# Working out two edge lists inside the stage that counts edges, in place of two stages after it

## The chip, the cores and the metric

The kernel runs on one core of a Trainium2 chip. The metric is the time of one execution on the device in microseconds (us), median of several executions; lower is better. The engines are TensorE (PE; its weight loads are PEld), VectorE (DVE), ScalarE (ACT), GpSimd (POOL) and SyncE (SP, which here only issues transfers). Each engine works through its own list of instructions in order and waits on semaphores for the others.

## The reference

Four graph layers run one after the other over 3125 nodes of 256 features and 50000 edges (`src`, `dst`, `edge_weight`), each with a residual and a normalisation:

```python
edge_index = jnp.stack([src, dst])
x = _layernorm(x + _L0_gnn_ref(x, edge_index, ...))               # GIN, 3 layers: sums over h[src] by dst, then two products
x = _layernorm(x + _L1_gnn_ref(x, edge_index, ...))               # attention over src and dst, 8 heads, softmax by dst
x = _layernorm(x + _L2_gnn_ref(x, edge_index, ...))               # deep GIN, 3 layers, 512 wide
x = _layernorm(x + _L3_gnn_ref(x, edge_index, edge_weight, ...))  # attention with the edge weight, 4 heads, sums by src
```

Nothing of this is changed. What is changed is how the kernel prepares the edges before the first layer.

## The kernel before

Edges are padded to 50176, that is 392 chunks of 128 (`CHUNKS`, `P`). Nodes are padded to 3200, 25 tiles (`TILES`) of 128. The kernel runs stage after stage, each in an `nc.Block()` of its own with a lane of code per engine; a stage ends when all its engines are done, and `sem.clear()` then clears its semaphores behind a barrier. The first stages are these.

`setup` loads the edges as columns (`srcf`, `dstf`, and `keyf`, the key src * 3200 + dst) and fills the DRAM tables.

`build_counts` builds a table in DRAM (`counts`) that says how often each pair of nodes occurs. It goes over 49 groups (`CGROUPS`) of 8 chunks (`CRING`), with two sets of buffers (h = 0, 1). For each group SP loads the rows of keys, broadcast to all partitions. VectorE runs `pairs` (L318 to L333): the keys (L322), eight comparisons of 1024 keys with a column of 128 keys (L328), and the part of them that is earlier in the same chunk (L332). TensorE sums those comparisons (`sums`, L357 to L366). VectorE runs `index` (L335 to L344), which turns the sums into values and addresses. GpSimd runs `add` (L377 to L385): eight indirect DMAs ("scatters" below, L383) that add 128 values each into `counts`. The order that matters stands in a few waits:

```python
dve.wait_ge(s_sc[h], 16 * (CRING * turn + 1))          # L337, index of group n: the scatters of group n - 2 have landed
dve.wait_ge(s_sum, n + 1)                              # L338: TensorE has summed group n
pool.wait_ge(s_idx[h], turn + 1)                       # L378, add of group n: index of group n is done
pool.wait_ge(s_sc[1 - h], 16 * (CRING * (turn + h) + 1))  # L380: the scatters of group n - 1 have landed
```

On VectorE `pairs` of group n + 1 stands ahead of `index` of group n.

`sort_edges` runs twice after that, as two stages: once for the list by dst (`s1`), once for the list by src (`s3`). It gives each edge its place in a list that is ordered by tile of nodes. Per edge column it works out the tile (L420 to L429), writes one-hot rows of the tile (L433, four pieces of 98 chunks), has TensorE count the edges of each chunk and tile (L487, 28 blocks of 14 chunks, `SORTC`) while ScalarE copies the counts to SBUF (L479), runs one running sum over all 9800 counts (L447), adds where each tile starts (L457), has TensorE work out the rank of each edge within its chunk (L492, 28 blocks), and picks from rank plus base the edge's own tile (L463, L465, L466 per block). The last lines (L468 to L473) make the address. The records of the edges go to `rec1` and `rec3` (L444).

`gin` is the next stage. It loads the counts (`gin_c`, L554), makes its tables on VectorE (L498, L499), and issues the scatters of the first list on GpSimd (L636); the second list is scattered in a later stage.

Of the kernel before, what the change touches and what calls it, by code (L numbers as in the profile page):

```python
# [10 lines left out]

# [58 lines left out]
SORTC = 14  # L70
PARTS = 3
# [61 lines left out]
def gnn_kernel(nc, A, out):  # L133
# [150 lines left out]

def build_counts(nc, A, T, K, PS):

# [4 lines left out]
    s_taken = sem("bc_taken")  # L291
    s_one, s_same, s_sum = sem("bc_one"), sem("bc_same"), sem("bc_sums")
    GC = CRING * P
    srow = A["src_row"].rearrange("(g n) -> g n", n=GC)
    drow = A["dst_row"].rearrange("(g n) -> g n", n=GC)
    with nc.sbuf_tensor("rows", [P, 2, 2, GC], I32) as R, nc.sbuf_tensor("keyrow", [P, 2, GC], F32) as KR, \
# [4 lines left out]
            nc.Block() as block:  # L301
        @block.sync
        def _(sp):
            def load(n, h, turn):
                sp.wait_ge(s_rfree[h], turn + 1)
                sp.dma_start(R[:, h, 0, :], row_bc(srow[bass.ds(n, 1), :].rearrange("a n -> (a n)"))).then_inc(s_row[h], 16)
                sp.dma_start(R[:, h, 1, :], row_bc(drow[bass.ds(n, 1), :].rearrange("a n -> (a n)"))).then_inc(s_row[h], 16)
            in_turn(sp, load, CGROUPS)

        @block.vector  # L310
        def _(dve):
# [4 lines left out]
            ch.reset()  # L316

            def pairs(n, h, turn):  # L318

                dve.wait_ge(s_row[h], 32 * (turn + 1))  # L320
                dve.sem_inc(s_taken, 1)
                ch.run(dve.scalar_tensor_tensor(out=KR[:, h, :], in0=R[:, h, 0, :], scalar=float(NP), in1=R[:, h, 1, :],  # L322
                                                op0=ALU.mult, op1=ALU.add))
                ch.run(dve.tensor_copy(KC[:, h, :], K["keyf"][:, bass.ds(n * CRING, CRING)]))
# [10 lines left out]
            def index(n, h, turn):  # L335
# [3 lines left out]
                dve.sem_inc(s_taken, 1)  # L339
# [6 lines left out]
            pairs(0, 0, 0)  # L346
            ch.reset()
            with dve.Fori(0, CGROUPS // 2) as it:
                for h in range(2):
                    pairs(2 * it + h + 1, 1 - h, it + h)  # L350
                    index(2 * it + h, h, it)
                ch.reset()
            index(CGROUPS - 1, 0, CGROUPS // 2)

        @block.tensor
        def _(pe):
            def sums(n, h, turn):  # L357
# [9 lines left out]
            in_turn(pe, sums, CGROUPS)  # L367
# [21 lines left out]
    sem.clear()  # L389


def sort_edges(nc, A, K, PS, name, keyf, otherf, width, shift, slots, addr, rec):

    sem = Semaphores(nc)
    n_ = lambda x: sem(f"{name}_{x}")
    s_self, s_ew, s_one, s_tot, s_evac, s_rank, s_placed = (n_(x) for x in ("self", "ew", "onehot", "totals", "evac", "rank", "placed"))
    ALL = TILES * CHUNKS
    N = CHUNKS // SORTC
    W = SORTC * TILES
    with nc.sbuf_tensor(f"{name}_h", [P, TILES, CHUNKS], F32) as H, nc.sbuf_tensor(f"{name}_g", [P, 1 + ALL], F32) as G, \  # L400
            nc.sbuf_tensor(f"{name}_oh", [P, CHUNKS, TILES], BF16) as OH, nc.sbuf_tensor(f"{name}_i", [P, CHUNKS], I32) as I, \
            nc.sbuf_tensor(f"{name}_tf", [P, CHUNKS], F32) as TF, nc.sbuf_tensor(f"{name}_lf", [P, CHUNKS], F32) as LF, \
            nc.sbuf_tensor(f"{name}_m", [P, 2, SORTC, TILES], F32) as M, nc.sbuf_tensor(f"{name}_pos", [P, CHUNKS], F32) as POS, \
            nc.sbuf_tensor(f"{name}_t", [P, 6, 1 + TILES], F32) as S, nc.sbuf_tensor(f"{name}_ti", [P, 2, TILES], I32) as SI, \
            nc.sbuf_tensor(f"{name}_ew", [P, CHUNKS], F32) as EW, nc.sbuf_tensor(f"{name}_of", [P, CHUNKS], F32) as OF, nc.sbuf_tensor(f"{name}_z", [P, 1], F32) as Z, nc.Block() as block:
        G3 = G[:, 0:ALL].rearrange("p (t c) -> p t c", t=TILES)
        GT = G[:, 0:ALL + 1:CHUNKS]
        bank = lambda n: PS[n % 8 // 2][:, n % 2 * 512:n % 2 * 512 + W].rearrange("p (c t) -> p c t", c=SORTC)

        @block.sync  # L410
        def _(sp):
            sp.dma_start(EW[:, :], A["ew_col"]).then_inc(s_ew, 16)

        @block.vector
        def _(dve):
            ch = Chain(dve, s_self)
            ch.run(dve.memset(Z[:, :], 0.0))
            ch.run(dve.memset(G[:, 0:1], 0.0))
            ch.run(dve.memset(S[:, :, 0:1], 0.0))
            ch(dve.tensor_scalar(I[:, :], keyf[:, :], 1.0 / width, None, ALU.mult))  # L420
            ch(dve.tensor_copy(TF[:, :], I[:, :]))
            ch(dve.scalar_tensor_tensor(out=LF[:, :], in0=TF[:, :], scalar=-float(width), in1=keyf[:, :], op0=ALU.mult, op1=ALU.add))
            ch(dve.tensor_scalar(POS[:, :], LF[:, :], 0.0, None, ALU.is_lt))
            ch.run(dve.tensor_tensor(TF[:, :], TF[:, :], POS[:, :], ALU.subtract))
            ch(dve.scalar_tensor_tensor(out=LF[:, :], in0=POS[:, :], scalar=float(width), in1=LF[:, :], op0=ALU.mult, op1=ALU.add))
            ch(dve.tensor_scalar(POS[:, :], LF[:, :], float(width), None, ALU.is_ge))
            ch.run(dve.tensor_tensor(TF[:, :], TF[:, :], POS[:, :], ALU.add))
            ch(dve.scalar_tensor_tensor(out=LF[:, :], in0=POS[:, :], scalar=-float(width), in1=LF[:, :], op0=ALU.mult, op1=ALU.add))
            ch(dve.tensor_scalar(TF[:, :], TF[:, :], float(TILES - 1), None, ALU.min))  # L429
            B = CHUNKS // 4  # L430
            for b in range(4):
                c = slice(b * B, (b + 1) * B)
                dve.tensor_tensor(OH[:, c, :], TF[:, c].unsqueeze(2).broadcast_to([P, B, TILES]),  # L433
                                  K["io25"][:, :].unsqueeze(1).broadcast_to([P, B, TILES]), ALU.is_equal).then_inc(s_one, 1)
            if width < P:
                ch(dve.tensor_scalar(POS[:, :], keyf[:, :], float(NODES), None, ALU.is_lt))
                ch(dve.scalar_tensor_tensor(out=LF[:, :], in0=LF[:, :], scalar=1.0, in1=POS[:, :], op0=ALU.add, op1=ALU.mult))
                ch(dve.tensor_scalar(LF[:, :], LF[:, :], 1.0, None, ALU.subtract))
                ch(dve.tensor_tensor(OF[:, :], otherf[:, :], POS[:, :], ALU.mult))
            else:  # L440
                ch(dve.tensor_copy(OF[:, :], otherf[:, :]))
            dve.wait_ge(s_ew, 16)
            for w, x in enumerate((OF, TF, LF, EW)):
                ch.run(dve.tensor_copy(rec[:, :, w], x[:, :]))  # L444

            dve.wait_ge(s_evac, N)
            ch(dve.tensor_tensor_scan(out=G[:, 1:], data0=H[:, :, :].rearrange("p t c -> p (t c)"),  # L447
                                      data1=Z[:, :].broadcast_to([P, ALL]), initial=0.0, op0=ALU.add, op1=ALU.max))
            ch(dve.tensor_tensor(S[:, 0, 1:], GT[:, 1:], GT[:, 0:TILES], ALU.subtract))
            ch(dve.tensor_scalar(SI[:, 0, :], S[:, 0, 1:], float(2 ** shift - 1), None, ALU.add))  # L450
            ch(dve.tensor_scalar(SI[:, 1, :], SI[:, 0, :], shift, None, ALU.logical_shift_right))
            ch(dve.tensor_copy(S[:, 1, 1:], SI[:, 1, :]))
            ch(dve.tensor_tensor_scan(out=S[:, 2, 1:], data0=S[:, 1, 1:], data1=Z[:, :].broadcast_to([P, TILES]),
                                      initial=0.0, op0=ALU.add, op1=ALU.max))
            ch(dve.scalar_tensor_tensor(out=S[:, 3, 1:], in0=S[:, 2, 0:TILES], scalar=float(2 ** shift), in1=GT[:, 0:TILES],
                                        op0=ALU.mult, op1=ALU.subtract))
            ch(dve.tensor_tensor(H[:, :, :], G3, S[:, 3, 1:].unsqueeze(2).broadcast_to([P, TILES, CHUNKS]), ALU.add))  # L457

            for n in range(N):
                c = slice(n * SORTC, (n + 1) * SORTC)  # L460
                m = M[:, n % 2, :, :]
                dve.wait_ge(s_rank, n + 1)
# [1899 lines left out]
```

## Time and profile before

| what | value |
|---|---|
| median of 3 runs | 6232.01 us (6228.51 to 6235.62) |
| the profiled execution, its own time | 6233.08 us |
| the profiled execution, its span | 6231.3 us |
| granted TensorE clock, mean over the span | 0.854 of full speed |
| busy share of the span | PE 58%, PEld 42%, DVE 55%, POOL 43%, ACT 26% |

The span runs from the first to the last instruction of the profiled execution; its own time is 1.78 us longer, and 1.07 us above the median. Busy shares are means over all stages, and the stages have different limits, so the stages around the change are read one by one.

### The profile page before, as it was taken

The numbers are of one execution on the slowest core, as the hardware profiler recorded it, in microseconds if no ns is written. First come the engines' busy times: TensorE is split into PE (matmuls) and PEld (weight loads), VectorE is DVE, ScalarE is ACT, GpSimd is POOL, SyncE is SP. The second block draws the span as 40 slices with busy tenths as digits, with TensorE's granted clock in tenths as the row PEclk, the third lists the DMA queues.
The fourth block names the chain that finished last, engine by engine and source line by source line (L and its number), as shares of the span: only waits on it lengthen the run. The fifth ranks groups of instructions, "written<-read, shape, count | busy, mean of one in ns | idle before, by whom it ended". The sixth has DMA issues, their size and how long they took to land. (4 is left out here: it accounts for less than half of the span.)

```text
span 6231.3 us, 89476 instructions
## 1 busy us (share of the span) xinstructions
PE 3625.1 (58%) x24239; PEld 2594.5 (42%) x24240; DVE 3425.8 (55%) x5579; ACT 1642.9 (26%) x6997; POOL 2666.0 (43%) x2394
## 2 busy tenths in 40 slices
PE   1111111399975111127777799999997756775773
PEld 1111110176653111126666466666665544553331
DVE  3444436734341999977776343222123249997665
ACT  0000001110012111138885100000002239996442
POOL 3777771275650000037774055223330027776662
PEclk9999999699987555569998899999999978887776
DMA  6333320143323111137775133122211248884333
GB/s 221 61 61 61 61 34 2 43 120 96 108 61 143 26 32 26 32 97 214 217 216 120 65 122 126 49 70 88 70 60 32 75 138 264 278 277 145 117 117 107
DMA packets 467073, 662.00 MB, mean 106 GB/s; under 512 B 198808, under 2 KB 352217, under 8 KB 465932
## 3 DMA queue, kind: packets, MB, share of 16 engines
q0 software_dynamic: 170448, 302.99, 19.3%
q1 hardware_dynamic: 208236, 321.35, 15.8%
q10 hardware_dynamic: 88272, 36.21, 2.2%
q8 instruction: 59, 0.97, 0.1%
q14 instruction: 58, 0.48, 0.0%
HBM read 573.81 MB, written 86.31 MB: 106 GB/s over the span
## 5 line engine op out<-in xcount | busy, mean ns | idle before, releaser
L1127 POOL DMA_INDIRECT ge_g<-gat_src,ge_ix x444 | 477.4, 1075 | 1044.6 <-PEq L1234 902.3
L383 POOL DMA_INDIRECT counts<-val,idx x392 | 646.8, 1650 | 233.6 <-issue 129.9
L568 PE MATMUL ps<-dc_c,dg_tab 128*128 128x384 f16 x2500 | 689.5, 329 | 8.3 <-DMA dc_c<-counts 8.3
L1029 DVE CUSTOM_DVE_ANT_0 gm_junk<-gm_ab,gm_mask 128x3200 bf16<-128x3200 f32 x200 | 684.5, 3486 | 0.0
L569 PE MATMUL ps<-dc_c,dg_tab 128*128 128x256 f16 x2500 | 684.2, 275 | 0.0
L362 PE MATMUL ps<-ones,same 128*128 128x1 bf16 x3136 | 124.6, 165 | 763.3 <-DVEq L333 763.3
L1443 POOL DMA_INDIRECT list<-rec,addr x392 | 389.3, 993 | 413.1 <-POOLq L125 224.7
L1256 PE MATMUL ps<-ge_m,ge_s 128*128 128x260 f32 x1776 | 465.6, 425 | 141.1 <-ACT ge_m L1227 129.4
L2068 ACT ACTIVATE as_j<-as_y 128x129 f32<-128x129 f32 x1664 | 492.8, 298 | 42.6 <-DVE as_y L2041 40.7
L2089 PE MATMUL ps<-ae_rt,as_st 128*128 x2496 | 385.6, 324 | 179.7 <-DVE as_y L2034 125.9
L636 POOL DMA_INDIRECT list<-rec,addr x392 | 414.2, 1057 | 132.1 <-issue 132.1
L1256 PEld LDWEIGHTS ps<-ge_m,ge_s 128*128 128x128 f32 x1776 | 371.1, 213 | 212.2 <-DVE gat_sums L1172 138.5
L1227 ACT ACTIVATE ge_m<-ge_g,ge_m 128x64 f32<-128x64 f32 x1776 | 432.0, 333 | 9.1
L362 PEld LDWEIGHTS ps<-ones,same 128*128 128x128 bf16 x3136 | 110.3, 104 | 766.9 <-DVEq L333 766.9
L2273 PE MATMUL ps<-aw_m,aw_s 128*128 128x260 f32 x832 | 331.7, 523 | 168.0 <-ACT aw_m L2259 83.8
L1004 PE MATMUL ps<-ident,gm_c 128*128 128x128 f16 x625 | 70.6, 311 | 602.1 <-DMA gm_c<-counts 602.1
L2089 PEld LDWEIGHTS ps<-ae_rt,as_st 128*128 128x128 bf16 x2496 | 282.2, 113 | 283.1 <-issue 198.5
L2170 POOL DMA_INDIRECT aw_f<-att_ft,ae_ix x312 | 296.2, 949 | 167.1 <-DVE aw_m L2193 92.9
L2012 POOL DMA_INDIRECT as_c<-att_sc,ae_ix x312 | 305.9, 980 | 98.2 <-issue 72.9
L1524 ACT ACTIVATE dg_st<-ps 128x384 f32<-128x384 f32 x100 | 38.3, 434 | 1106.8 <-PE ps L1385 1105.6
L1468 DVE TENSOR_TENSOR dc_zt<-ps,dg_st 128x384 f32<-128x384 f32 x100 | 44.4, 485 | 507.4 <-PE ps L569 482.2
L568 PEld LDWEIGHTS ps<-dc_c,dg_tab 128*128 128x128 f16 x2500 | 246.6, 99 | 173.5 <-issue 15.3
(322 smaller groups left out, 7868.0 us busy)
## 6 DMA issues: line engine op xcount, KB each, us to landing
gin_c<-counts SPq DMA_DIRECT2D x75, 800.0 KB
dc_c<-counts SPq DMA_DIRECT2D x75, 800.0 KB, 4.6
rows<-src_row SPq DMA_DIRECT2D x49, 512.0 KB, 4.2
rows<-dst_row SPq DMA_DIRECT2D x49, 512.0 KB, 5.2
counts<-zeros SPq DMA_DIRECT2D x25, 800.0 KB
gm_c<-counts ACTq DMA_DIRECT2D x25, 800.0 KB, 4.8
tab<-dc_hl POOLq DMA_DIRECT2D x12, 1280.0 KB
dg_tab<-tab ACTq DMA_DIRECT2D x12, 1280.0 KB
```

The source lines that it names most:

```text
L383: pool.indirect_dma_start(out=T["counts"], out_offset=bass.IndirectOffsetOnAxis(ap=IX[:, h, k:k + 1], axis=0), in_=VA[:, h, k:k + 1], in_o ...
L568: pe.matmul(ps[:, 0:HALF], w, C[:, q, s % ST, 0:HALF], start=first, stop=end, skip_group_check=True)
L569: m = pe.matmul(ps[:, 512:512 + REST], w, C[:, q, s % ST, HALF:SW], start=first, stop=end, skip_group_check=True)
L636: pool.indirect_dma_start(out=T["list1"], out_offset=bass.IndirectOffsetOnAxis(ap=K["addr1"][:, c:c + 1], axis=0), in_=K["rec1"][:, c, :], ...
L1029: done.append(ch.run(dve.tensor_tensor_reduce(out=J[:, q % 2, :], in0=AB[:, q, :], in1=MK[:, h, :], scale=1.0, scalar=-FAR, op0=ALU.subtra ...
L1127: pool.indirect_dma_start(out=G[:, n % 2, k, :], out_offset=None, in_=T["gat_src"], in_offset=bass.IndirectOffsetOnAxis(ap=IX[:, c:c + 1], ...
L1227: act.activation(o[:, q * HID:(q + 1) * HID], x[:, q * HID:(q + 1) * HID], ACT.Copy, scale=M[:, h, k, 1, GB + q:GB + q + 1]).then_inc(s_ma, 1)
L1256: m = pe.matmul(PS[q][:, 512 * b:512 * b + GB + HB], S[:, h, k, :], M[:, h, k, b, :], start=k % 2 == 0, stop=k % 2 == 1)
L1443: pool.indirect_dma_start(out=T["list3"], out_offset=bass.IndirectOffsetOnAxis(ap=K["addr3"][:, c:c + 1], axis=0), in_=K["rec3"][:, c, :], ...
L2068: act.activation(J[:, k % 2, q, :], Y[:, k % RING, q * ATT:(q + 1) * ATT], ACT.Copy, accum_out=E[:, h, k * PH + q:k * PH + q + 1]).then_in ...
L2089: m = pe.matmul(o, S[:, h, k, :], RT[:, j, bass.ds(tiles[k], 1), u].rearrange("p a w -> p (a w)"), start=j == 0, stop=j == PARTS - 1)
L2273: pe.matmul(PS[k][:, 512 * h:512 * h + PW], S[:, h, k, :], M[:, h, k, :], start=True, stop=True).then_inc(s_mg, 1)
```

## The change

The two stages `sort_edges` go. Their work moves into `build_counts`. On VectorE a generator (`placing`) holds the work of one list cut in pieces; the two lists follow each other, and `next(lists, None)` runs one piece before each group's `index` and one after it. A list has 41 pieces: 3 for the tiles, 4 for the one-hot rows, 1 for the records, 14 for the ranks (two blocks each), 1 for the totals, 8 for the running sum, 8 for the bases (49 chunks each), 2 for the addresses. The loop over groups on VectorE is written out (it was a hardware loop over two groups). On TensorE four blocks follow each of seven groups (from group 4 and from group 25, `LISTED`); per block it makes the counts, adds them to a total and makes the ranks. ScalarE copies the counts. The rank of an edge is now picked straight from PSUM, and its base is picked apart from it, from the running sum, which is done in place with its start value read from the element before.

```diff
-                sort_edges(nc, A, K, PS, "s1", K["dstf"], K["srcf"], P, 8, SLOT1, K["addr1"], K["rec1"])
-                sort_edges(nc, A, K, PS, "s3", K["srcf"], K["dstf"], TN, 7, SLOTS, K["addr3"], K["rec3"])
...
+LISTED = (4, 25)
...
+def placing(dve, K, W, L, job, keyf, otherf, width, shift, slots, addr, rec):
...
+    for b in range(4):
+        c = slice(b * B, (b + 1) * B)
+        dve.tensor_tensor(OH[:, c, :], TF[:, c].unsqueeze(2).broadcast_to([P, B, TILES]),
+                          K["io25"][:, :].unsqueeze(1).broadcast_to([P, B, TILES]), ALU.is_equal).then_inc(L["onehot"], 1)
+        yield
...
+    for n in range(SBLOCKS):
...
+        dve.wait_ge(L["product"], first + n + 1)
+        ch(dve.tensor_tensor(m, rank(n), OH[:, c, :], ALU.mult))
+        dve.sem_inc(L["taken"], 1)
+        ch.run(dve.tensor_reduce(POS[:, c], m, AX.X, ALU.add))
+        if n % 2:
+            ch.sync()
+            yield
...
+    for q in range(8):
+        a = q * Q
+        x = H[:, 1 + a:1 + a + Q]
+        ch(dve.tensor_tensor_scan(out=x, data0=x, data1=Z[:, :].broadcast_to([P, Q]), initial=H[:, a:a + 1], op0=ALU.add, op1=ALU.max))
+        yield
+    for q in range(8):
+        c = slice(q * 49, (q + 1) * 49)
+        ch(dve.tensor_tensor(M[:, :, :], G3[:, :, c].rearrange("p t c -> p c t"), OH[:, c, :], ALU.mult))
+        ch(dve.tensor_reduce(BASE[:, c], M[:, :, :], AX.X, ALU.add))
...
+            sp.dma_start(EW[:, :], A["ew_col"]).then_inc(L["ew"], 16)
             in_turn(sp, load, CGROUPS)
...
-            with dve.Fori(0, CGROUPS // 2) as it:
-                for h in range(2):
-                    pairs(2 * it + h + 1, 1 - h, it + h)
-                    index(2 * it + h, h, it)
-                ch.reset()
-            index(CGROUPS - 1, 0, CGROUPS // 2)
+            pairs(0)
+            for n in range(CGROUPS):
+                if n + 1 < CGROUPS:
+                    pairs(n + 1)
+                next(lists, None)
+                index(n)
+                next(lists, None)
+                if n % 2:
+                    ch.reset()
+            for _ in lists:
+                pass
...
+            def ranks(job, n):
+                b = job * SBLOCKS + n
+                if b >= 2:
+                    pe.wait_ge(L["evac"], b - 1)
+                    pe.wait_ge(L["taken"], b - 1)
+                some = OH[:, n * SORTC:(n + 1) * SORTC, :]
+                pe.matmul(every(n), K["onesb"][:, :], some, start=True, stop=True)
+                pe.matmul(W["total"], K["onesb"][:, :], some, start=n == 0, stop=n == SBLOCKS - 1, skip_group_check=True)
+                pe.matmul(W["rank"](n), K["late"][:, :], some, start=True, stop=True).then_inc(L["product"], 1)
```

## Rows read from the trace of the kernel before

**Rows 1.** Busy time by stage: stretch, length, each engine's busy us (instructions), clock, DMA.
```profile
74.80:974.80 900.00, 138.49 (x4900) 134.49 (x4900) 398.08 (x735) 0.00 (x0) 647.79 (x394) 1.00 0.34 57
974.80:1205.50 230.70, 44.53 (x112) 12.51 (x112) 201.22 (x244) 37.02 (x57) 0.00 (x0) 0.79 0.01 2
```

**Rows 2.** POOL in order of time, one group of eight scatters: start us, us.
```profile
504.88 1.54 POOL L383 DMA_INDIRECT counts<-val,idx  x1 [2.17 <-DMA counts<-val,idx]
...
518.62 1.54 POOL L383 DMA_INDIRECT counts<-val,idx  x1 [0.30 <-issue]
522.35 1.54 POOL L383 DMA_INDIRECT counts<-val,idx  x1 [2.19 <-DMA counts<-val,idx]
```

**Rows 3.** DVE in order of time, the same group.
```profile
504.38 0.17 DVE L340 CAST val<-ps 128x8 f16<-128x8 f32 x1 [8.64 <-DMA counts<-val,idx]
...
504.66 0.17 DVE L343 TENSOR_TENSOR idx<-tmp,kcol 128x8 int32<-128x8 f32 x1
505.17 1.22 DVE L322 SCALAR_TENSOR_TENSOR keyrow<-rows 128x1024 f32<-128x1024 int32 x1 [0.35 <-DVE idx L343]
...
506.63 5.78 DVE L328 TENSOR_SCALAR same<-keyrow,kcol 128x1024 bf16<-128x1024 f32 x8
...
512.51 0.69 DVE L332 TENSOR_TENSOR own<-same,late 128x1024 bf16<-128x1024 bf16 x1
```

**Rows 4.** Waits of the counting stage: who waited for whom, us, times, longest.
```profile
DVE val L340 <- DMA counts<-val,idx: 404.0, 46, 16.2
POOL counts L383 <- DMA counts<-val,idx: 103.7, 47, 2.3
```

**Rows 5.** All engines in order of time, at the two ends of the removed stages.
```profile
954.66 1.54 POOL L383 DMA_INDIRECT counts<-val,idx  x1 [0.30 <-issue]
974.80 0.33 SPq L412 DMA_DIRECT2D s_ew<-ew_col  x1
974.94 0.36 DVE L420 TENSOR_SCALAR s_i<-dstf 128x392 int32<-128x392 f32 x1
...
1205.95 0.39 SPq L554 DMA_DIRECT2D gin_c<-counts  x1
```

**Rows 6.** Groups by line in the removed stages: count, busy us, mean ns, idle before.
```profile
L463 DVE TENSOR_TENSOR s_m<-ps,s_h 128x350 f32<-128x350 f32 x56 | 42.9, 766 | 0.1
L447 DVE TENSOR_TENSOR_SCAN s_g<-s_h,s_z 128x9800 f32<-128x9800 f32 x2 | 41.1, 20575 | 15.8 <-ACT s_h L479 15.8
...
L465 DVE TENSOR_TENSOR s_m<-s_m,s_oh 128x350 f32<-128x350 f32 x56 | 29.3, 524 | 8.6 <-DVE s_m L463 1.3
L466 DVE TENSOR_REDUCE s_pos<-s_m 128x14 f32<-128x350 f32 x56 | 29.0, 518 | 1.9
L433 DVE TENSOR_TENSOR s_oh<-s_tf,io 128x2450 bf16<-128x2450 f32 x8 | 21.1, 2707 | 0.1
...
L424 DVE TENSOR_TENSOR s_tf<-s_tf,s_pos 128x392 f32<-128x392 f32 x2 | 1.1, 568 | 0.1
```

**Rows 7.** DVE and POOL in order of time, where the second counting group's keys are made.
```profile
107.69 1.22 DVE L322 SCALAR_TENSOR_TENSOR keyrow<-rows 128x1024 f32<-128x1024 int32 x1 [0.88 <-DVE idx L343]
...
107.81 2.84 POOL L383 DMA_INDIRECT counts<-val,idx  x1 [0.30 <-issue]
```

**Rows 8.** DVE and POOL in order of time in gin: scatters of the first list.
```profile
1285.87 1.49 DVE L654 TENSOR_TENSOR gin_hb<-gin_h,gin_rows 128x1280 f32<-128x1280 f32 x1 [0.25 <-DVE gin_own L647]
...
1286.05 2.15 POOL L636 DMA_INDIRECT list<-rec,addr  x1 [0.30 <-issue]
1300.18 1.49 DVE L498 CAST gin_next<-gin_r 128x1280 f32 x1 [0.16 <-DVE gin_h L670]
1301.16 0.96 POOL L636 DMA_INDIRECT list<-rec,addr  x1 [0.30 <-issue]
1622.05 0.98 POOL L636 DMA_INDIRECT list<-rec,addr  x1 [0.30 <-issue]
1622.24 1.49 DVE L667 TENSOR_TENSOR gin_r<-gin_r,gin_rows 128x1280 f32<-128x1280 f32 x1
```

More of the change, by code:

```diff
@@ L12 @@
+import itertools
 import concourse.bass as bass
@@ L70 @@
 SORTC = 14
+SBLOCKS = CHUNKS // SORTC
+LISTED = (4, 25)
 PARTS = 3
@@ L290, in build_counts @@
     s_rfree, s_sc = [sem("bc_rfree0"), sem("bc_rfree1")], [sem("bc_scat0"), sem("bc_scat1")]
-    s_taken = sem("bc_taken")
     s_one, s_same, s_sum = sem("bc_one"), sem("bc_same"), sem("bc_sums")
+    L = {x: sem("pl_" + x) for x in ("ew", "onehot", "product", "taken", "evac", "done")}
+    L["self"] = [sem("pl_self0"), sem("pl_self1")]
     GC = CRING * P
+    W25 = SORTC * TILES
     srow = A["src_row"].rearrange("(g n) -> g n", n=GC)
@@ L300, in build_counts @@
             nc.sbuf_tensor("idx", [P, 2, CRING], I32) as IX, nc.sbuf_tensor("val", [P, 2, CRING], F16) as VA, \
-            nc.Block() as block:
+            nc.sbuf_tensor("pl_h", [P, 1 + TILES * CHUNKS], F32) as H, nc.sbuf_tensor("pl_oh", [P, CHUNKS, TILES], BF16) as OH, \
+            nc.sbuf_tensor("pl_m", [P, 49, TILES], F32) as M, nc.sbuf_tensor("pl_z", [P, 1], F32) as Z, \
+            nc.sbuf_tensor("pl_i", [P, CHUNKS], I32) as I, nc.sbuf_tensor("pl_v", [P, 6, CHUNKS], F32) as V, \
+            nc.sbuf_tensor("pl_s", [P, 3, TILES], F32) as SM, nc.sbuf_tensor("pl_si", [P, 2, TILES], I32) as SI, nc.Block() as block:
+        TF, LF, OF, POS, BASE, EW = (V[:, n, :] for n in range(6))
+        place = lambda b: b[:, 0:W25].rearrange("p (c t) -> p c t", c=SORTC)
+        every = lambda n: place(PS[2 + n % 2][:, 0:512])
+        W = {"H": H, "OH": OH, "M": M, "Z": Z, "I": I, "TF": TF, "LF": LF, "OF": OF, "POS": POS, "BASE": BASE, "EW": EW, "S": SM, "SI": SI,
+             "total": place(PS[0][:, 512:]), "rank": lambda n: place(PS[2 + n % 2][:, 512:])}
         @block.sync
@@ L315, in _, with pairs @@
             ch(dve.memset(ONE[:, :], 1.0))
-            ch.reset()
-            def pairs(n, h, turn):
+            def pairs(n):
+                h, turn = n % 2, n // 2
                 dve.wait_ge(s_row[h], 32 * (turn + 1))
-                dve.sem_inc(s_taken, 1)
                 ch.run(dve.scalar_tensor_tensor(out=KR[:, h, :], in0=R[:, h, 0, :], scalar=float(NP), in1=R[:, h, 1, :],
                                                 op0=ALU.mult, op1=ALU.add))
-                ch.run(dve.tensor_copy(KC[:, h, :], K["keyf"][:, bass.ds(n * CRING, CRING)]))
+                ch.run(dve.tensor_copy(KC[:, h, :], K["keyf"][:, n * CRING:(n + 1) * CRING]))
                 ch.sync()
@@ L333, in pairs, with index @@
                 dve.sem_inc(s_same, 1)
-            def index(n, h, turn):
+            def index(n):
+                h, turn = n % 2, n // 2
                 dve.wait_ge(s_sc[h], 16 * (CRING * turn + 1))
                 dve.wait_ge(s_sum, n + 1)
-                dve.sem_inc(s_taken, 1)
                 ch.run(dve.tensor_copy(VA[:, h, :], PS[h][:, 0:CRING]))
@@ L344, in index, with _, sums @@
                 dve.sem_inc(s_idx[h], 1)
-            pairs(0, 0, 0)
-            ch.reset()
-            with dve.Fori(0, CGROUPS // 2) as it:
-                for h in range(2):
-                    pairs(2 * it + h + 1, 1 - h, it + h)
-                    index(2 * it + h, h, it)
-                ch.reset()
-            index(CGROUPS - 1, 0, CGROUPS // 2)
+            lists = itertools.chain(
+                placing(dve, K, W, L, 0, K["dstf"], K["srcf"], P, 8, SLOT1, K["addr1"], K["rec1"]),
+                placing(dve, K, W, L, 1, K["srcf"], K["dstf"], TN, 7, SLOTS, K["addr3"], K["rec3"]))
+            pairs(0)
[9 more added lines that the diff above has]
+                pass
+        @block.scalar
+        def _(act):
+            H3 = H[:, 1:].rearrange("p (t c) -> p t c", t=TILES)
+            for job in range(2):
+                if job:
+                    act.wait_ge(L["done"], 1)
+                for n in range(SBLOCKS):
+                    act.wait_ge(L["product"], job * SBLOCKS + n + 1)
+                    act.activation(H3[:, :, n * SORTC:(n + 1) * SORTC].rearrange("p t c -> p c t"), every(n), ACT.Copy).then_inc(L["evac"], 1)
         @block.tensor
         def _(pe):
-            def sums(n, h, turn):
+            def sums(n, h, turn=None):
                 pe.wait_ge(s_same, n + 1)
@@ L366, in sums, with counted @@
                 m.then_inc(s_sum, 1)
-            in_turn(pe, sums, CGROUPS)
+            def ranks(job, n):
[7 more added lines that the diff above has]
+                pe.matmul(W["rank"](n), K["late"][:, :], some, start=True, stop=True).then_inc(L["product"], 1)
+            def counted(first, last):
+                for n in range(first, min(first + first % 2, last)):
+                    sums(n, n % 2)
+                with pe.Fori((first + 1) // 2, last // 2) as it:
+                    for h in range(2):
+                        sums(2 * it + h, h)
+                for n in range(last // 2 * 2, last):
+                    sums(n, n % 2)
+            done = 0
+            for job, start in enumerate(LISTED):
+                counted(done, start)
+                for n in range(SBLOCKS // 4):
+                    sums(start + n, (start + n) % 2)
+                    if n == 0:
+                        pe.wait_ge(L["onehot"], 4 * (job + 1))
+                    for b in range(4):
+                        ranks(job, 4 * n + b)
+                done = start + SBLOCKS // 4
+            counted(done, CGROUPS)
         @block.gpsimd
@@ L388, in _ @@
                 pool.wait_ge(s_sc[h], 16 * (CRING * ((CGROUPS + 1 - h) // 2) + 1))
[L389 to L462, printed above, removed]
-                ch(dve.tensor_tensor(m, bank(n), H[:, :, c].rearrange("p t c -> p c t"), ALU.add))
-                dve.sem_inc(s_placed, 1)
-                ch(dve.tensor_tensor(m, m, OH[:, c, :], ALU.mult))
-                ch.run(dve.tensor_reduce(POS[:, c], m, AX.X, ALU.add))
-            ch.sync()
-            ch(dve.tensor_copy(I[:, :], POS[:, :]))
-            ch(dve.tensor_scalar(addr[:, :], I[:, :], P - 1, None, ALU.bitwise_and))
-            ch(dve.tensor_copy(TF[:, :], addr[:, :]))
-            ch(dve.tensor_scalar(addr[:, :], I[:, :], 7, None, ALU.logical_shift_right))
-            ch(dve.tensor_copy(POS[:, :], addr[:, :]))
-            ch.run(dve.scalar_tensor_tensor(out=addr[:, :], in0=TF[:, :], scalar=float(slots), in1=POS[:, :], op0=ALU.mult, op1=ALU.add))
-        @block.scalar
-        def _(act):
-            for n in range(N):
-                act.wait_ge(s_tot, n + 1)
-                act.activation(H[:, :, n * SORTC:(n + 1) * SORTC].rearrange("p t c -> p c t"), bank(n), ACT.Copy).then_inc(s_evac, 1)
-        @block.tensor
-        def _(pe):
-            for n in range(N):
-                pe.wait_ge(s_one, min((n + 1) * SORTC * 4 // CHUNKS + 1, 4))
-                if n >= 8:
-                    pe.wait_ge(s_evac, n - 7)
-                pe.matmul(bank(n), K["onesb"][:, :], OH[:, n * SORTC:(n + 1) * SORTC, :], start=True, stop=True).then_inc(s_tot, 1)
-            pe.wait_ge(s_evac, N)
-            for n in range(N):
-                if n >= 8:
-                    pe.wait_ge(s_placed, n - 7)
-                pe.matmul(bank(n), K["late"][:, :], OH[:, n * SORTC:(n + 1) * SORTC, :], start=True, stop=True).then_inc(s_rank, 1)
```

60 lines of the change are left out of this document (added).

## The prediction, made before the change was run

> **What bounds the kernel now.** I read the stages first, because the change takes two of them away. By stretch of time [rows 1] the counting stage (74.8 to 974.8 us) has POOL busy for 648 of 900 us and DVE for 398; no engine is full. The two list stages (974.8 to 1205.5) are almost DVE alone: 201 of 231 us, with POOL at 0 and DMA at 1%. So two stages stand one behind the other, one led by POOL and one by DVE.
>
> Next, what sets the length of a counting group. POOL's rows in order of time [rows 2] show eight scatters, 0.30 us apart, then 2.2 us until the last has landed, then the next eight: groups start at 504.88 and 522.35, so 17.5 us each, 49 of them. In the waits of the stage [rows 4], POOL waits for landings 47 times (103.7 us, 2.2 each) and for nothing else that another engine does. DVE's longest wait is the same landing: 404 us in 46 waits, 8.8 us a group. DVE's group [rows 3] runs from 504.38 (the start of `index`) to 513.20 (the end of L332), 8.8 us, and then waits. `index` of a group needs the landing of the group two before, and POOL needs that `index` only when the next group has landed, a whole group later. So POOL and the landing set this stage; DVE has 8.8 us free in each group and may be late by nearly a group without holding POOL.
>
> Last, the two ends of what goes away [rows 5]. The last scatter starts at 954.66 and ends at 956.20; the first list stage starts at 974.80, so 18.6 us pass while the counting stage ends. `gin` issues its first load at 1205.95.
>
> **What goes away.** From 974.80 to 1205.95, 231.15 us. The 18.6 us of the stage's end stay, since the same scatters stand ahead of them; `gin` starts behind them in place of the first list. Both list addresses are then done, because they belong to the stage that ended.
>
> **What DVE gets, and whether it fits.** Per list [rows 5, 6]: 10 small instructions for the tiles, between 0.36 (L420) and 0.57 (L424), 4.7 us; four one-hot pieces at 2.71, 10.8; 28 rank blocks of one product (by L465 0.52) and one sum (L466, 0.52), 29.1; some 18 more small ones for records, totals and addresses, 7.3. L465 and L433 (0.52 for 350 elements, 2.71 for 2450) give 1.04 ns an element and 0.16 us fixed. The running sum took 20.58 for 9800 elements and a piece has 1225: (20.58 - 0.16) / 8 + 0.16 = 2.71 a piece, 21.7 for eight. A base piece multiplies 49 x 25 elements that are read across the tiles, as L463 reads them: (0.766 - 0.16) / 350 = 1.73 ns an element, so 1225 take 2.12 + 0.16 = 2.28; read at L433's rate they would take 1.43. I take 2.28, since the order of the elements is that of L463. Its sum over 25 takes 1.44 (L466, 0.52 for 350, gives the same rate). Eight such pieces are 29.8. That is 103 us a list and 206 us for both, in 82 pieces. There are 98 places for them, so the last piece runs at group 40 of 49 and nothing is left for the end. 206 us over 41 groups are 5.0 a group against 8.8 free. The fullest groups hold two base pieces: 8.8 + 2 x 3.7 = 16.3, still under 17.5. DVE's time is therefore covered and costs nothing by itself. If that cover were gone, each us that a group runs over 17.5 would be paid once per such group.
>
> TensorE had 112 products in 44.5 us [rows 1], 0.40 each. Four blocks of three make 4.8 us on top of its 138.5 / 49 = 2.8 us a group. ScalarE had 57 instructions in 37 us, 0.65 each, so 2.6 a group. Both are far under 17.5. The rank pieces add a wait of DVE for TensorE's products; behind it on DVE stand `index` or the next `pairs`, and behind those POOL and TensorE's sums. The products of a group are issued behind sums that DVE released a group earlier, so I count no wait. `index` waits on sums that stand ahead of the blocks of its own group. SP's transfers have one more ahead of the rows, at the start only.
>
> **What it costs POOL.** This is the term that decides. In `gin` a scatter takes 0.96 us when nothing disturbs it [rows 8]. The one that starts at 1286.05, 0.18 us into a product of two SBUF operands (1285.87 to 1287.36), takes 2.15: it loses 1.19 of the 1.31 us that were left of that product. So a scatter that starts inside such an instruction is held until its end, less 0.12. The one at 1622.05 starts 0.19 before such a product and takes 0.98, so it isn't touched once it is under way. The one at 1301.16 starts inside a copy with one operand of the same 1.49 us and takes 0.96: one operand at 1.04 ns an element holds nothing. The counting stage shows the same [rows 7]: the scatter that starts 0.12 into the keys' instruction takes 2.84 in place of 1.54. In the steady group it escapes, because POOL starts 0.29 ahead of that instruction [rows 2, 3].
>
> The new stage has 40 long instructions with two SBUF operands: 8 one-hot pieces and 16 running sums of 2.71, and 16 base products of 2.28. Rank products read PSUM and the sums have one operand; I count nothing for them. A piece runs right after `index`, so beside POOL's first scatters, or after L332, so about the fifth; in both cases scatters follow each other every 1.84 us, and POOL has nothing to make up a loss with. An instruction of length d catches the first scatter that starts inside it. That start is, on the mean, 0.92 into it, so the loss is d - 0.92 - 0.12: 1.67 for 2.71 and 1.24 for 2.28. Sum: 24 x 1.67 + 16 x 1.24 = 59.9 us. The bounds: if each starts just behind a scatter's start, the next start is 1.84 in, and d - 1.84 - 0.12 gives 24 x 0.75 + 16 x 0.32 = 23 us; if each catches a start at once, d - 0.12 gives 24 x 2.59 + 16 x 2.16 = 97 us. I take the mean, because pieces stand at two places of the group and their phases differ. The 16 small ones of 0.57 [rows 6] lose (0.57 - 0.12)^2 / (2 x 1.84) = 0.06 each, 1 us.
>
> The Trainium skill (SBUF — State Buffer, Who interferes with whom) puts such holds down to a port pair that VectorE and GpSimd share, and says that copies had stalled transfers issued by GpSimd where `tensor_tensor` and `tensor_reduce` had not. By that sentence the 40 long instructions would cost nothing and the span would come out some 61 us shorter than mine; the 2.15 us scatter speaks against it here. The same section also says that an instruction with two SBUF inputs contends with a GpSimd instruction that reads SBUF, and a scatter reads its addresses there: by that the trace agrees.
>
> **The start.** Ahead of the first `index`, and so of the first scatter, now stand the first four small instructions, 0.36 to 0.57 each with their gaps, 1.9 us, and one issue on SP ahead of the rows (0.33, with its gap 0.5): 2.5 us, at most 4.
>
> **The sum.** 6231.3 - 231.15 + 59.9 + 1 + 2.5 = 6063.6 us of span. The profiled execution's own time is 1.78 longer: 6065. That execution lay 1.07 above the median of its runs, which I leave out as less than 0.2% (12 us), about what a measurement of this kernel can tell from no change.
>
> **Rivals.**
>
> *POOL is hardly held.* One-hot rows and running sums each read one operand that is repeated (a broadcast column), and the phase can lock so that POOL starts ahead of each long instruction, as it does in the steady group [rows 2, 3]. For it speaks that POOL and DVE start from the same landing. Against it, the 1.84 period is shorter than 2.28, so the next start is caught. The hold is then 0 to 23 us: 6004 to 6028. The skill's sentence on `tensor_tensor` would give the low end of this.
>
> *POOL is held more.* Pieces that start at the same moment as POOL's first scatter, and rank pieces that hold too. The start of POOL (504.88) lies 0.05 after the end of `index` (504.66 + 0.17), so the second piece begins within 0.1 or so of it, and if it begins first the whole length is lost; this would give the 97 us above. If also the 56 rank products held a scatter for their 0.52 at most, 29 us more. 6102 to 6131, or to 6150 with waits of the rank pieces that I counted as none. For it speaks how near the two starts lie; against it, only half of the pieces stand there.
>
> *Slower: DVE becomes what a group waits for.* Should each DVE instruction in turn be held by the scatter that runs beside it, groups would follow DVE. To lose all of the 228.6 us (231.15 - 2.5) in 41 groups, a group must grow by 5.6 to 23.1 us, against 16.3 at the fullest: each of some 13 instructions with two operands or of L328's kind would have to wait 0.5 us. Eight of L328 beside POOL take 5.78 us [rows 3], 0.72 each, so waits of that size aren't there now. It would end at 6233 or more.
>
> *The lists don't fit and the rest follows at the end.* 82 pieces in 98 places leave 16 spare; a wait moves all behind it, but drops no piece. I give it nothing of its own.
>
> **Chances and range.** Forecast (23 to 97 us of hold) 0.55; hardly held 0.2; held more 0.2; DVE sets the group, between the rivals or slower, 0.05. The forecast's own range is 6028 to 6102. To hold 8 in 10 it takes in most of the two neighbours: 6006 to 6118. Faster by over 0.2%: 0.96; within: 0.01; slower: 0.03.
>
> **What would show it.** The list stages' rows are gone and `gin`'s first load is issued some 18.6 us after the last scatter's end, with the last scatter's start near 954.66 + 63 = 1018. POOL's L383 rows have a mean above 1.65, by 61 / 392 = 0.16, and the long ones (3 to 4 us) start inside one-hot, running-sum or base rows; none inside rank pieces. POOL's wait for landings stays near 104 us in 47. DVE's wait for landings falls from 404 us to about 404 - 206 + 61 = 259. Wrong would be: L383 at 1.65 still (no hold); POOL waiting for `index`; gaps of DVE at rank products; or an end of the stage longer than 18.6 us.

## The result, and the profile after

| what | before | after |
|---|---|---|
| median on one chip, four runs each | 6230.26 us (6225.65 to 6235.62) | 6084.93 us (6080.46 to 6086.28) |
| the profiled execution, own time | 6233.08 us | 6084.54 us |
| its span | 6231.3 us | 6082.8 us |

The changed kernel is faster: 0.9765 of the time before, with an interval of 0.9748 to 0.9782. That is inside the range, 20 us above the predicted point.

The stages by stretch of time, after (columns as in [rows 1]):

```profile
73.60:1067.30 993.70, 192.93 (x5068) 152.50 (x5068) 602.58 (x964) 44.92 (x56) 734.26 (x393) 1.00 0.31 52
1067.30:6082.80 5015.50, 3437.45 (x19227) 2441.88 (x19227) 2822.13 (x4583) 1607.31 (x6940) 2015.11 (x1988) 0.83 0.39 116
```

The two list stages are gone. DVE's 602.58 us in the counting stage are 204.5 more than in [rows 1], the 206 us that the prediction put there. POOL's work has grown as well, by 86.5 us with the same number of scatters. The end of the stage, in order of time (start us, us):

```profile
1046.79 1.54 POOL L528 DMA_INDIRECT counts<-val,idx  x1 [0.30 <-issue]
...
1067.77 0.97 SPq L595 DMA_DIRECT2D gin_c<-counts  x2
```

The last scatter ends at 1048.33, 92.1 us later than in [rows 5], and `gin` issues its first load 19.44 us behind that. Two waits of the counting stage, after (who waited for whom, us, times, longest):

```profile
DVE val L439 <- DMA counts<-val,idx: 295.9, 46, 16.2
...
POOL counts L528 <- DMA counts<-val,idx: 108.8, 47, 4.6
```

POOL waits for the landings 5.1 us longer than in [rows 4], and for no `index` (that wait has no row). DVE still waits 6.4 us a group. Its work is covered, as forecast. The groups by line (count, busy us, mean ns, idle before):

```profile
L356 DVE TENSOR_TENSOR_SCAN pl_h<-pl_h,pl_z 128x1225 f32<-128x1225 f32 x16 | 44.3, 2770 | 2.4 <-DVE idx L442 0.6
L360 DVE TENSOR_TENSOR pl_m<-pl_h,pl_oh 128x1225 f32<-128x1225 f32 x16 | 38.1, 2378 | 2.4 <-DVE idx L442 0.9
...
L336 DVE TENSOR_TENSOR pl_m<-ps,pl_oh 128x350 f32<-128x350 f32 x56 | 28.9, 517 | 4.2 <-DVE idx L442 1.5
...
L323 DVE TENSOR_TENSOR pl_oh<-pl_v,io 128x2450 bf16<-128x2450 f32 x8 | 21.7, 2711 | 1.2 <-DVE idx L442 0.6
...
L528 POOL DMA_INDIRECT counts<-val,idx x392 | 733.7, 1872 | 240.5 <-issue 131.7 <-DMA counts<-val,idx 108.8
```

The pieces last what the prediction gave them (2.77 for 2.71, 2.38 for 2.28, 0.52, 2.71). The scatters have gone from a mean of 1.65 us to 1.87, that is 86.9 us in 392. Where they are held shows in order of time, DVE and POOL together, at four places:

```profile
197.88 0.52 DVE L336 TENSOR_TENSOR pl_m<-ps,pl_oh 128x350 f32<-128x350 f32 x1
198.00 1.54 POOL L528 DMA_INDIRECT counts<-val,idx  x1 [2.63 <-DMA counts<-val,idx]
...
331.04 0.17 DVE L442 TENSOR_TENSOR idx<-tmp,kcol 128x8 int32<-128x8 f32 x1
331.35 2.77 DVE L356 TENSOR_TENSOR_SCAN pl_h<-pl_h,pl_z 128x1225 f32<-128x1225 f32 x1
331.47 4.00 POOL L528 DMA_INDIRECT counts<-val,idx  x1 [2.22 <-DMA counts<-val,idx]
...
342.40 2.77 DVE L356 TENSOR_TENSOR_SCAN pl_h<-pl_h,pl_z 128x1225 f32<-128x1225 f32 x1
343.98 2.54 POOL L528 DMA_INDIRECT counts<-val,idx  x1 [0.30 <-issue]
...
907.21 1.23 DVE L422 SCALAR_TENSOR_TENSOR keyrow<-rows 128x1024 f32<-128x1024 int32 x1
907.39 2.78 POOL L528 DMA_INDIRECT counts<-val,idx  x1 [2.15 <-DMA counts<-val,idx]
```

At 331.47 a scatter starts 0.12 us into a running sum and takes 4.00 in place of 1.54: it loses 2.46 of the 2.65 us that were left of that sum. At 343.98 one starts 1.58 into the next sum, and loses 1.00 of 1.19. A rank product, 0.12 ahead of the scatter at 198.00, costs it nothing. And at 907.39, in a group that holds no piece at all, a scatter starts 0.18 into the keys' instruction and takes 2.78. In [rows 2, 3] POOL had been first there.

What a scatter takes over 1.54 us is called its hold from here on. This is the hold of all 392 scatters of each trace, put to the DVE instruction that was running when the scatter started:

| DVE instruction running at the start | before: scatters, us | after: scatters, us |
|---|---|---|
| running sum | | 16, 35.1 |
| base product | | 16, 20.2 |
| one-hot piece | | 8, 15.5 |
| keys (L322, now L422) | 2, 2.0 | 20, 20.3 |
| comparisons (L328, now L428) | 117, 24.5 | 115, 26.1 |
| own chunk (L332, now L432) | 45, 12.8 | 36, 10.1 |
| rank products and their sums | | 42, 0.0 |
| none | 206, 0.1 | 125, 0.6 |
| all, with small ones | 43.1 | 130.0 |

So the accounting of the spans, 6231.3 to 6082.8, is: -231.15 for the list stages, +0.17 for a later first scatter, +86.9 for longer scatters, +5.1 for landings, +0.8 at the stage's end, and -10.3 behind `gin`'s first load (5025.35 before, 5015.0 after), where the code is the same. They add up to -148.5.

### The profile page after: what moved, and what is told of

Its sections match the earlier page's. It is cut to its first block and busy times, and to the rows that moved or that the text cites. A ratio compares the mean times of both kernels' runs of the same rounds, so it can differ in the third digit from the quotient of the medians.

```text
span 6082.8 us, 89309 instructions
## 1 busy us (share of the span) xinstructions
PE 3630.4 (60%) x24295; PEld 2594.4 (43%) x24296; DVE 3434.2 (56%) x5565; ACT 1653.5 (27%) x6997; POOL 2751.8 (45%) x2394
## 3 DMA queue, kind: packets, MB, share of 16 engines
q0 software_dynamic: 170448, 302.99, 19.8%
## 5 line engine op out<-in xcount | busy, mean ns | idle before, releaser
L528 POOL DMA_INDIRECT counts<-val,idx x392 | 733.7, 1872 | 240.5 <-issue 131.7
L2109 ACT ACTIVATE as_j<-as_y 128x129 f32<-128x129 f32 x1664 | 492.7, 298 | 38.5 <-DVE as_y L2082 35.1
L609 PE MATMUL ps<-gin_c,gin_tab 128*128 128x384 f16 x1000 | 280.2, 331 | 93.3 <-DMA gin_c<-counts 82.3
```

The source lines that it names most:

```text
L528: pool.indirect_dma_start(out=T["counts"], out_offset=bass.IndirectOffsetOnAxis(ap=IX[:, h, k:k + 1], axis=0), in_=VA[:, h, k:k + 1], in_o ...
L609: pe.matmul(ps[:, 0:HALF], w, C[:, q, s % ST, 0:HALF], start=first, stop=end, skip_group_check=True)
L2109: act.activation(J[:, k % 2, q, :], Y[:, k % RING, q * ATT:(q + 1) * ATT], ACT.Copy, accum_out=E[:, h, k * PH + q:k * PH + q + 1]).then_in ...
```

## The experiments

The theory: an instruction of VectorE with two operands in SBUF holds each scatter that starts behind it, and where it catches one is not a matter of chance but set by a tenth of a microsecond between two starts. The rivals: it is the length of the pieces that holds POOL, wherever they read; or it is the written-out loop; or the tail behind `gin`'s load. Experiments 1 to 4 ran on one chip (before there: 6235.70), 5 to 8 on one (6236.45), 9 and 10 on one (6243.81). Line numbers below are those of each kernel.

**1. The loop alone.** In the kernel before, VectorE's loop over groups is written out; the list stages stay. With the hardware loop went two increments of a semaphore that nothing in the kernel waits for (`s_taken`), one ahead of `pairs` and one ahead of `index`, as in the changed kernel.

```diff
-                dve.sem_inc(s_taken, 1)
...
-            with dve.Fori(0, CGROUPS // 2) as it:
...
+            for n in range(CGROUPS):
+                if n + 1 < CGROUPS:
+                    pairs(n + 1)
+                index(n)
```

> The kernel before, with VectorE's loop over groups written out as in the changed kernel, its two extra semaphore increments per group gone, and no lists in it; the two list stages stay. If scatters are lost to where VectorE's two-operand instructions fall, the keys' instruction now comes right after the index and each group is like groups 40 to 45 of the changed kernel, 18.7 in place of 17.5 us: 46 groups x 1.15 = 53 us more, 6283, and a scatter's mean goes from 1.65 to 1.79 us. If the groups without pieces are slow for another reason (what the lists leave behind), it stays at 6230.

6269.85 us, 1.0053 of before (1.0036 to 1.0070). The last scatter ends at 1002.85, 46.7 us later. DVE and POOL in order of time, and the scatters' group:

```profile
208.54 1.23 DVE L319 SCALAR_TENSOR_TENSOR keyrow<-rows 128x1024 f32<-128x1024 int32 x1 [0.24 <-DVE idx L339]
208.63 2.87 POOL L378 DMA_INDIRECT counts<-val,idx  x1 [2.20 <-DMA counts<-val,idx]
```

```profile
L378 POOL DMA_INDIRECT counts<-val,idx x392 | 695.9, 1775 | 232.5 <-issue 128.8 <-DMA counts<-val,idx 103.5 <-DVEq L340 0.3
```

Without a single piece, the keys' instruction now stands ahead of POOL's first scatter in 46 groups and costs 56.8 us there. The stage's end moved by 46.7 us where 53 were expected. The whole grew by 34 only: in the profiled execution 10.7 us came back behind `gin`'s load (5014.7 in place of 5025.4). That part isn't explained (experiment 8).

**2. Pieces behind POOL's start.** The changed kernel, but VectorE waits behind `index` until POOL is past the landing that releases both engines and about to issue its eight scatters (POOL signals that with `s_one`), and takes four idle increments before its next instruction.

```diff
+                if n:
+                    dve.wait_ge(s_one, n)
+                for _ in range(4):
+                    dve.sem_inc(s_gap, 1)
```

> The changed kernel; VectorE waits after each index until POOL has begun its group (POOL's own count of groups) and then does four idle semaphore increments, before the next piece. If holds depend on who starts first, pieces after the index no longer catch the first scatter but the second, 1.6 us in: some 18 long instructions lose about 1.0 (0.6 for base products) in place of 2.5 (2.1), 26 us less, and the six groups without pieces 8 us less: 6050, between 6040 and 6065. If the time comes from the written-out code, more waits or more traffic, it stays at 6085 or rises by up to 15.

6059.79 us, 0.9714 (0.9698 to 0.9730), as expected. The hold falls from 130.0 to 102.4 us: running sums 23.4, keys 15.9, one-hot 12.3, bases 11.3. The scatters' group:

```profile
L532 POOL DMA_INDIRECT counts<-val,idx x392 | 706.1, 1801 | 241.5 <-issue 132.0 <-DMA counts<-val,idx 109.5
```

No piece was shortened; only its start moved.

**3. The second operand in PSUM.** The changed kernel, with the zero column of the running sums and the row of tile numbers of the one-hot pieces put in PSUM. Lengths and places stay.

```diff
-            nc.sbuf_tensor("pl_m", [P, 49, TILES], F32) as M, nc.sbuf_tensor("pl_z", [P, 1], F32) as Z, \
+            nc.sbuf_tensor("pl_m", [P, 49, TILES], F32) as M, \
...
+ "Z": PS[1][:, 512:513], "IO": PS[1][:, 513:513 + TILES]
```

> The changed kernel; the zero column of the running sums and the row of tile numbers for the one-hot rows are put in PSUM, so that these 24 long instructions have one SBUF operand. If two SBUF operands are what holds a scatter, their 35 and 15 us go and at most 15 come back elsewhere as the phases move: 6035 to 6050; no scatter that starts in them is longer than 1.6 us. If any VectorE work of that length holds POOL, or the cause is code or traffic, it stays at 6085.

6037.57 us, 0.9678 (0.9662 to 0.9694), as expected. DVE and POOL in order of time:

```profile
336.20 2.77 DVE L357 TENSOR_TENSOR_SCAN pl_h<-pl_h,ps 128x1225 f32<-128x1225 f32 x1 [0.15 <-DVE idx L443]
336.32 1.54 POOL L529 DMA_INDIRECT counts<-val,idx  x1 [2.19 <-DMA counts<-val,idx]
```

This pair decides between the theory and the first rival. The running sum is as long as before (2.77), POOL starts as far into it (0.12), and the scatter takes 1.54 in place of 4.00. Over the stage the hold by running sums and one-hot pieces went from 50.6 us to 0.

**4. The bases from PSUM too.** Experiment 3, and ScalarE copies the finished running sums to PSUM, from where VectorE multiplies them in 28 blocks a list (47 pieces a list in place of 41).

```diff
-LISTED = (4, 25)
+LISTED = (4, 28)
...
+        dve.wait_ge(L["based"], first + n + 1)
+        ch(dve.tensor_tensor(m, W["base"](n), OH[:, c, :], ALU.mult))
...
+                    act.activation(W["base"](n), G3[:, :, n * SORTC:(n + 1) * SORTC].rearrange("p t c -> p c t"), ACT.Copy).then_inc(L["based"], 1)
```

> As the run with PSUM operands, and the bases are copied to PSUM by ScalarE (28 blocks of 14 chunks per list), so that VectorE's base products read PSUM too; 47 pieces a list in place of 41. If two SBUF operands are the cause, the 20 us of the base products go as well, and some of the 20 us of the keys' instruction: 6005 to 6030. If VectorE's or ScalarE's work in the stage is what costs, it is no faster than 6085.

6009.54 us, 0.9640 (0.9624 to 0.9656), as expected. The scatters' group, then DVE and POOL in order of time:

```profile
L538 POOL DMA_INDIRECT counts<-val,idx x392 | 653.9, 1668 | 241.4 <-issue 131.8 <-DMA counts<-val,idx 109.6
```

```profile
852.07 1.54 POOL L538 DMA_INDIRECT counts<-val,idx  x1 [0.30 <-issue]
852.53 1.23 DVE L426 SCALAR_TENSOR_TENSOR keyrow<-rows 128x1024 f32<-128x1024 int32 x1
853.92 1.63 POOL L538 DMA_INDIRECT counts<-val,idx  x1 [0.30 <-issue]
```

The scatters are nearly back at the mean of before, the stage's last one ends at 968.79, and 50.1 us of hold are left, 11.2 by keys that catch 19 scatters and 12.6 by the own-chunk product (L436). More pieces and a longer ScalarE cost nothing that shows.

**5. Experiment 4 with the wait of experiment 2.** The four lines of experiment 2's diff.

> The run with the bases by ScalarE, and VectorE waits after each index until POOL has begun its group, with four idle increments. If what is left there is the keys' instruction catching scatters (11 us in 19 of them), some of it goes and nothing else changes: 5998 to 6012. If the wait costs VectorE time that counts, it gets slower than 6010.

6025.51 us, 0.9665 (0.9649 to 0.9681): not as expected. The last scatter ends 13.5 us later than in experiment 4.

```profile
866.29 1.23 DVE L426 SCALAR_TENSOR_TENSOR keyrow<-rows 128x1024 f32<-128x1024 int32 x1
867.29 1.96 POOL L542 DMA_INDIRECT counts<-val,idx  x1 [0.30 <-issue]
```

The wait that moved the first piece behind the first scatter's start also moved the keys' instruction behind it, by some 0.4 us, onto the start of a later scatter: there it catches 44 in place of 19, for 24.4 in place of 11.2 us. A delay that helps one instruction places the next.

**6. The own-chunk product's operand in PSUM.** Experiment 5, and the row that the own-chunk product multiplies with (`late`) put in PSUM.

```diff
-                ch(dve.tensor_tensor(OW[:, h, :, :], own, K["late"][:, :].unsqueeze(1).broadcast_to([P, CRING, P]), ALU.mult))
+                ch(dve.tensor_tensor(OW[:, h, :, :], own, LATE.unsqueeze(1).broadcast_to([P, CRING, P]), ALU.mult))
```

> As the run with both, and the row that is multiplied into the comparisons of the own chunk (the 0.69 us instruction of two SBUF operands that ends each group's pairs) is read from PSUM, which makes it longer (some 1.2 us). If two SBUF operands hold POOL, its 12 us of holds go although it is longer: 5985 to 6000. If the length of VectorE's work holds POOL, it is 10 to 25 us slower than the run with both.

6011.00 us, 0.9637 (0.9621 to 0.9653), 14.5 less than experiment 5; the last scatter ends 10.9 us earlier. The total misses what was expected, because it was built on experiment 5's. The product and the scatters by line:

```profile
L438 DVE TENSOR_TENSOR own<-same,ps 128x1024 bf16<-128x1024 bf16 x49 | 59.8, 1221 | 1.7
...
L544 POOL DMA_INDIRECT counts<-val,idx x392 | 653.2, 1666 | 244.4 <-issue 133.0 <-DMA counts<-val,idx 111.4
```

The product takes 1.22 us in place of 0.69, and it holds POOL for 1.3 us in place of 12.6: a longer instruction that costs less.

**7. Experiment 1 with the two increments.** The loop stays written out.

```diff
+                dve.sem_inc(s_taken, 1)
...
+                dve.sem_inc(s_taken, 1)
```

> The kernel before with VectorE's loop written out, but with its two semaphore increments per group kept (one ahead of the index, one ahead of the keys). If these are what let POOL start first, the keys' instruction catches a scatter in none or half of the groups: 6235 to 6255, against 6270 without them. If the sequencing of the hardware loop did it, it stays at 6265 to 6275.

6222.32 us, 0.9978 (0.9968 to 0.9987), 13 us below what was expected. DVE and POOL in order of time:

```profile
204.26 1.54 POOL L381 DMA_INDIRECT counts<-val,idx  x1 [2.29 <-DMA counts<-val,idx]
204.42 1.23 DVE L321 SCALAR_TENSOR_TENSOR keyrow<-rows 128x1024 f32<-128x1024 int32 x1 [0.34 <-DVE idx L342]
```

POOL is 0.16 ahead again, the keys hold two scatters for 1.4 us in place of 46 for 56.8, and the last scatter ends at 953.29, 2.9 us earlier than in the kernel before. So writing the loop out costs nothing, and the two increments, which order nothing, were what let POOL start first. Where the rest of the 14 us below the kernel before comes from isn't shown: the profiled execution, at 6232.55, was the longest of the ten.

**8. The kernel before, profiled once more.** Nothing is edited; the question is the 10.3 us behind `gin`'s first load.

> The kernel before, profiled once more. If the 10 us that all changed kernels gain behind gin's first load, in stages whose code is the same, are spread between executions, this profile has them too, in part: its time from gin's first load to the end lies 3 to 12 us below the 5025 of the first profile. If they belong to the written-out loop, it stays at 5025 within 3.

6235.76 us, one execution. By stretch of time, from 0.2 us ahead of `gin`'s first load to the end:

```profile
1205.60:6234.00 5028.40, 3450.45 (x19227) 2450.70 (x19227) 2820.18 (x4583) 1607.43 (x6940) 2014.97 (x1988) 0.83 0.39 116
```

Behind the load that is 5028.2, so in this execution it did not come down, as it was to do if the 10 us were spread between executions. Experiment 7, on the same chip and with the loop written out, had 5028.4, so the tail is not the work of the written-out loop either. Over the twelve profiled executions, with the same code, it goes with the end of the counting stage: 5025 to 5030 in the four whose last scatter ended before 960 us, 5017 to 5022 in the four between 965 and 983, 5013 to 5015 in the four after 1002. So part of what the stage loses comes back behind it, and part of what it gains goes. This is seen side by side and not tested; what ties the two stays open.

**9. Experiment 4 with the own-chunk product's operand in PSUM.** No wait; the edit of experiment 6.

> The run with the bases by ScalarE, without the wait for POOL, and with the row of the own chunk read from PSUM. If two SBUF operands hold POOL, the 12.6 us of that instruction's holds go and the keys' instruction, half a microsecond longer after the group's start no more, stays near 11 us: 5992 to 6005. If the wait for POOL was not what cost 16 us in the run with both, this comes out at 6010 or more.

6009.23 us, 0.9619 (0.9606 to 0.9633), on a chip where the kernel before took 6243.81. The microseconds miss what was expected; the stage does not: its last scatter ends at 958.11, 10.7 us earlier than in experiment 4, with 37.6 us of hold left. The stretch behind `gin`'s load took 5029.6 in place of 5017.2, and that took the gain back.

```profile
L540 POOL DMA_INDIRECT counts<-val,idx x392 | 641.4, 1636 | 242.7 <-issue 132.5 <-DMA counts<-val,idx 109.5 <-DVEq L449 0.6
```

**10. Experiment 9 with the two increments of experiment 7.**

> The same with the two semaphore increments per group kept. Groups without pieces then have the keys' instruction behind the start of the first scatter; there are few of them here (two or three), and in the others it moves by some 0.1 us against the scatters, either way: within 8 us of the run without them.

6004.95 us, 0.9613 (0.9600 to 0.9627), 4 us from experiment 9 and so as expected. The last scatter ends 7.0 us later (965.07): where a piece stands between `index` and the keys, the increments no longer help, while they were worth 49.6 us between experiments 1 and 7. These two have the lowest ratios, but their intervals overlap those of experiments 4 and 6.

## Why the prediction held, and where it was off

**What goes away, the cover of DVE, the end of the stage.** The 231.15 us went as forecast, DVE's 206 us came out as 204.5 and hid behind POOL, and the 18.6 us of the end became 19.4. The start cost 0.17 us and not 2.5. No DVE gaps at rank products or waits of POOL for `index` appeared, so the rival in which DVE sets the group fell.

**The hold of POOL** was the right mechanism and is shown by experiment 3. Its size was off, 86.9 us for 61, in two terms.

The first is the sentence that the keys' instruction "escapes" in the steady group, because POOL starts 0.29 ahead of it. I took that as given and did not ask whether the change would keep it. It adds 18.3 us (20.3 for 2.0). The change drops the two increments, DVE gets to its next instruction 0.14 us behind `index` (331.21 to 331.35) where [rows 3] show 0.34, and POOL's start comes second. Experiments 1 and 7 show that this alone is worth some 55 us of hold when no piece stands between.

The second is the 0.92 us that I took as the mean start of a scatter within a long instruction. The starts are not spread: of the 40 long instructions, 24 had a scatter start within 0.2 us of their own start, as at 331.47, and 13 had one some 1.6 us in. 17 of the 24 caught the first scatter of their group, which is what the rival *POOL is held more* asked for: the piece began first, and nearly its whole length was lost. The other 7 caught the fifth or sixth. Running sums cost 35.1 us in place of 26.7 and one-hot pieces 15.5 in place of 13.4; base products, at 20.2, met the forecast's 19.8 by luck: 7 cost 2.07 each and the other 9 some 0.65, none near the mean of 1.24. The 0.12 us that I let each loss fall short was 0.19 here (2.46 of 2.65, 1.00 of 1.19). Other instructions shifted by smaller amounts both ways.

**Landings** were said to stay near 104 us and took 108.8; every kernel with pieces has 108 to 112, those without 103 to 106. I didn't try what lengthens them. DVE's wait for landings, 296 in place of 259, follows from the stage's length: 404 - 204.5 of work + 93.7 of a longer stage is 293.

**Two misses partly met.** The hold, the landings, the start and the end put the span 29.5 us above the forecast, and the 10.3 us behind `gin`'s load, which no step of mine foresaw, brought it to 19.2 above: that much of the nearness is luck. The hold lies inside the bounds that I gave the pieces (23 to 97 us), and the pieces alone at 70.8.

**Two operands against one.** The runs show that the same running sum of 2.77 us holds a scatter for 2.46 us with both operands in SBUF and for nothing with one in PSUM. The Trainium skill (SBUF — State Buffer, Who interferes with whom) says that an instruction of VectorE with at most one SBUF input, outside what it calls the 2-port perf modes, does not contend with GpSimd, and that one with two contends with a GpSimd instruction that reads SBUF. By that the trace agrees for the pieces, the keys and the own-chunk product. Its remark that `tensor_tensor` had not stalled transfers issued by GpSimd is not borne out here: 16 base products held scatters for 20.2 us, and the measurement decides.

Two SBUF operands are not the only thing that holds POOL. The comparisons (L428) read one SBUF tensor and a column, and 115 scatters that start in them take 0.23 us more each: 90 of them, before and after alike, lose all of what was left of the comparison but 0.04 us (mostly 0.23 of 0.27). So the reading of [rows 8] in the prediction, that one operand holds nothing, was too wide. It cost the sum little, because the comparisons hold 24.5 us before and 26.1 after. The copy of [rows 8] took 1.49 us for 1280 elements and a comparison takes 0.73 for 1024; whether that rate is what tells them apart, no run shows. Keys with an operand in PSUM were not tried.

## What to carry to other kernels

Before work is hidden behind another engine, look at what it reads, and not only at how long it is: with one operand in PSUM it was free here, with both in SBUF it cost POOL nearly its own length. Where two engines are released by the same event, a margin of a tenth or two between their starts is part of the schedule, so ask of each instruction that a change adds or drops there, an idle semaphore increment too, whose start comes first after it. A loss estimated from the mean phase needs a look at whether the phase is free.

## What the runs showed that I had not expected

- Two semaphore increments on VectorE, which nothing waited for, were worth 49.6 us of the stage's end (last scatter at 1002.85 without them, 953.29 with them).
- A longer instruction can be the cheaper one: the own-chunk product went from 0.69 to 1.22 us with its operand in PSUM, and the kernel became 14.5 us faster (experiments 5 and 6).
- The scatter at 907.39 lost 1.24 us with 1.05 left of the keys' instruction, so more than what was left, where running sums cost 0.19 less than that. A copy of the group's column of keys (L424) stands right behind the keys:

```profile
908.36 0.16 DVE L424 COPY kcol<-keyf 128x8 f32<-128x8 f32 x1
```

It ends at 908.52, and the hold (907.39 + 1.24) at 908.63, 0.11 later. All 18 scatters that lose to the keys after the change are held until 0.11 behind that copy's end, and so are the 22 that start in the copy itself before the change. So the copy is what adds the rest, as far as the order of the rows can tell; no edit tested it.
